# Count one-hots from bf16 tables with the repetition outside, and the inverse root of the degrees at the end of the first layer

## The diff under test

In `prepare`, the slots' high and low parts are copied to bf16 once, the two iota tables are laid out once in full (32 or 16 rows of 42 edge columns), and each one-hot is built with the 42 edge columns innermost and the 32 or 16 values outside. TensorE then reads each one-hot column with a step of 42 elements. `inverse_root` leaves `prepare` and is called on VectorE behind the loop of `gin_first`; the degrees and their square roots move to buffers that live through the kernel. `count_pass` is changed in the same way.

```diff
-        hot_hi = sb("hot_hi", [P, 2, CT * W, 32], BF16)
-        hot_lo = sb("hot_lo", [P, 2, CT * W, 16], BF16)
+        hi_b = sb("hi_b", [P, S * W], BF16)
+        lo_b = sb("lo_b", [P, S * W], BF16)
+        hi_at = sb("hi_at", [P, 32, CT * W], BF16)
+        lo_at = sb("lo_at", [P, 16, CT * W], BF16)
+        hot_hi = sb("hot_hi", [P, 2, 32, CT * W], BF16)
+        hot_lo = sb("hot_lo", [P, 2, 16, CT * W], BF16)
...
-                        ins = nc.tensor.matmul(bank[k][0:32, at:at + 16], hot_hi[:, u, j, :], hot_lo[:, u, j, :],
+                        ins = nc.tensor.matmul(bank[k][0:32, at:at + 16], hot_hi[:, u, :, j], hot_lo[:, u, :, j],
                                                start=w == 0, stop=w == W - 1)
...
+                nc.vector.tensor_copy(hi_at[:, :, :].rearrange("p a (s w) -> p a s w", w=W),
+                                      iota_hi[:, :, :].rearrange("p w a -> p a w").unsqueeze(2).to_broadcast([P, 32, CT, W])
+                                      ).then_inc(chain_c, 1)
+                nc.vector.tensor_copy(lo_at[:, :, :], wide(iota_lo[:, :], CT * W)).then_inc(chain_c, 1)
                 dve.wait_ge(near_in, 16 * (G + 2))
...
+                nc.vector.tensor_copy(hi_b[:, :], hi_i[:, :]).then_inc(slots_ready, 1)
+                nc.vector.tensor_copy(lo_b[:, :], lo_i[:, :]).then_inc(slots_ready, 1)
+                dve.wait_ge(slots_ready, NB + 4)
                 for k in range(NCH):
                     u = k % 2
                     if k >= 2:
                         dve.wait_ge(tiles_counted, (k - 1) * CT)
                     at = slice(k * CT * W, (k + 1) * CT * W)
-                    nc.vector.tensor_tensor(
-                        hot_hi[:, u, :, :].rearrange("p (s w) a -> p s w a", w=W),
-                        hi_i[:, at].rearrange("p (s w) -> p s w", w=W).unsqueeze(3).to_broadcast([P, CT, W, 32]),
-                        iota_hi[:, :, :].unsqueeze(1).to_broadcast([P, CT, W, 32]), ALU.is_equal).then_inc(hot_ready, 1)
-                    nc.vector.tensor_tensor(
-                        hot_lo[:, u, :, :], wide(lo_i[:, at], 16),
-                        iota_lo[:, :].unsqueeze(1).to_broadcast([P, CT * W, 16]), ALU.is_equal).then_inc(hot_ready, 1)
+                    nc.vector.tensor_tensor(hot_hi[:, u, :, :], hi_b[:, at].unsqueeze(1).to_broadcast([P, 32, CT * W]),
+                                            hi_at[:, :, :], ALU.is_equal).then_inc(hot_ready, 1)
+                    nc.vector.tensor_tensor(hot_lo[:, u, :, :], lo_b[:, at].unsqueeze(1).to_broadcast([P, 16, CT * W]),
+                                            lo_at[:, :, :], ALU.is_equal).then_inc(hot_ready, 1)
...
-                dve.wait_ge(root_ready, 1)
-                inverse_root(nc, dve, c, deg, sqdeg, rs0, d, 9 + NB + 7)
...
                 run_pipeline(dve, sh, step, -2, S)
+                inverse_root(nc, dve, c, c["deg"], c["sqdeg"], rs0, root_step, 0)
```

More of the change, by code:

```diff
@@ L176, in graph_kernel @@
             "rsdeg": sb("rsdeg", [P, sh.S * T]),
+            "deg": sb("deg", [P, sh.S * T]),
+            "sqdeg": sb("sqdeg", [P, sh.S * T]),
             "sp_passed": ctx.enter_context(nc.semaphore("sp_passed")),
@@ L259, in prepare @@
         counts = sb("counts", [32, S, 16], BF16)
-        deg = sb("deg", [P, S * T])
-        sqdeg = sb("sqdeg", [P, S * T])
-        rs0 = sb("rs0", [P, S * T])
         pad_src = sb("pad_src", [1, sh.PAD], I32)
@@ L394, in _ @@
                 act.wait_ge(deg_ready, NB)
-                nc.scalar.activation(sqdeg[:, :], deg[:, :], ACT.Sqrt).then_inc(root_ready, 1)
+                nc.scalar.activation(c["sqdeg"][:, :], c["deg"][:, :], ACT.Sqrt).then_inc(root_ready, 1)
                 act.wait_ge(bias_in, 16)
@@ L429, in _ @@
                     if s == 0:
-                        pe.wait_ge(slots_ready, NB + 2)
+                        pe.wait_ge(slots_ready, NB + 4)
                     k, at, u = s // BT, (s % BT) * 16, s // CT % 2
@@ L491, in _ @@
                                                in1=within[:, G:G + 2], op0=ALU.mult, op1=ALU.add).then_inc(chain_c, 1)
-                dve.wait_ge(chain_c, 1)
+                dve.wait_ge(chain_c, 3)
                 nc.vector.tensor_scalar(start_c[:, 0:2], later[:, 0:2], starts[:, 0:1], None, ALU.add).then_inc(start_ready, 1)
@@ L545, in _ @@
                 nc.vector.tensor_copy(srcs_c[:, :, :], run_c[:, 0, :, :]).then_inc(chain_c, 1)
-                dve.wait_ge(chain_c, 2)
+                dve.wait_ge(chain_c, 4)
                 nc.vector.tensor_scalar(lo_c[:, :, :], keys_c[:, :, :], 0.0, None, ALU.is_ge).then_inc(chain_c, 1)
-                dve.wait_ge(chain_c, 4)
+                dve.wait_ge(chain_c, 6)
                 for k in range(5):
@@ L551, in _ @@
                                                    in1=lo_c[:, k, :], op0=ALU.is_lt, op1=ALU.mult).then_inc(chain_c, 1)
-                dve.wait_ge(chain_c, 9)
+                dve.wait_ge(chain_c, 11)
                 nc.vector.scalar_tensor_tensor(out=held_c[:, :, :], in0=keys_c[:, :, :], scalar=1.0, in1=in_c[:, :, :],
@@ L558, in _ @@
                     dve.wait_ge(spread_done, b + 1)
-                    nc.vector.tensor_scalar(deg[:, b * SB * T:(b + 1) * SB * T], bank[b][:, 0:SB * T], 1.0, None,
+                    nc.vector.tensor_scalar(c["deg"][:, b * SB * T:(b + 1) * SB * T], bank[b][:, 0:SB * T], 1.0, None,
                                             ALU.add).then_inc(deg_ready, 1)
@@ L620, in count_pass @@
         hot_c = sb("hot_c", [EP, 8, NCOL], BF16)
-        deg = sb("deg", [P, NCOL])
-        sqdeg = sb("sqdeg", [P, NCOL])
-        rs0 = sb("rs0", [P, NCOL])
         bank = [ctx.enter_context(nc.psum_tensor(f"n_pb{i}", [P, 512], F32)) for i in range(len(SPLITS))]
         made, dst_in, split, hot_ready, counted = sem("made"), sem("dst_in"), sem("split"), sem("hot"), sem("counted")
-        deg_ready, root_ready, d = sem("deg"), sem("root"), sem("dve")
+        deg_ready, root_ready = sem("deg"), sem("root")
         with nc.Block() as block:
@@ L707, in _ @@
                     for n, (lo, hi) in enumerate(SPLITS):
-                        nc.vector.tensor_scalar(deg[:, lo:hi], bank[n][:, 0:hi - lo], 1.0, None,
+                        nc.vector.tensor_scalar(c["deg"][:, lo:hi], bank[n][:, 0:hi - lo], 1.0, None,
                                                 ALU.add).then_inc(deg_ready, 1)
                     dve.wait_ge(root_ready, 1)
-                    inverse_root(nc, dve, c, deg, sqdeg, rs0, d, 0)
                 with dve.Else():
@@ L960, in gin_first @@
         hout = sb("hout", [P, 2, T, DH])
+        rs0 = sb("rs0", [P, S * T])
         psT = [ps("psT0"), ps("psT1")]
@@ L970, in gin_first @@
                                                   sem("a_lo"))
-        b_done, b_read = sem("b_done"), sem("b_read")
+        b_done, b_read, root_step = sem("b_done"), sem("b_read"), sem("root_step")
         with nc.Block() as block:
```

## The computation

```python
h = relu(layernorm(x))                                   # (100000, 128)
agg = segment_sum(h[src], dst)                           # GIN layer 1, then layer 2 alike
h1 = relu(relu((h + agg) @ W1a + b1a) @ W1b + b1b)       # 256 wide
x = x + (relu((h1 + segment_sum(h1[src], dst)) @ W2a + b2a) @ W2b + b2b)
h = relu(layernorm(x))
deg = 1 + number of edges that end in the node
r = rsqrt(deg)
for W, b in ((W1, b1), (W2, b2)):                        # two GCN layers
    h = relu(r * (segment_sum((h * r)[src], dst) + h * r) @ W + b)
return x + h
```

## Where the time went without the edit

| what | value |
|---|---|
| time, median of 3 runs | 4061.25 us (4056.85 to 4061.9) |
| profiled execution: its own time / its span | 4068.08 us / 4066.3 us |
| busy over the span: PE / DVE / ACT / POOL | 93% / 82% / 65% / 56% |
| mean granted clock of TensorE | 0.992 |
| window 50 to 100 us: PE / DVE / ACT / POOL busy | 25.07 / 48.16 / 5.77 / 10.31 us |
| window 300 to 400 us: PE / DVE / ACT / POOL busy | 99.64 / 92.46 / 66.22 / 45.78 us |

### Its profile

The page is one execution under the profiler, slowest core; times in us unless marked ns, Lnnn a source line. Parts: engine busy times, 40 slices in busy tenths (PEclk is TensorE's granted clock), DMA queues, the critical chain, the costliest instruction groups (busy, mean ns, idle before and its releaser), DMA issues. The chain is left out here.

```text
span 4066.3 us, 103217 instructions
## 1 busy us (share of the span) xinstructions
PE 3778.2 (93%) x24956; PEld 3257.4 (80%) x24956; DVE 3336.3 (82%) x11458; ACT 2629.6 (65%) x5989; POOL 2271.3 (56%) x2607
## 2 busy tenths in 40 slices
PE   2799999999999899999999999997989897888888
PEld 2688888888888788888888888886777776777777
DVE  6899999999999788888888888885656665877877
ACT  0566666666666589999999999995555553222222
POOL 4444444444444354555555454544777776777776
PEclk9999999999999999999999999998999999999999
DMA  1344444444444477777877777775777776999998
GB/s 30 120 149 150 148 152 151 149 151 149 154 148 152 139 229 251 248 251 250 252 249 251 248 250 250 250 244 173 218 219 218 219 218 218 296 288 286 292 291 269
DMA packets 392051, 851.05 MB, mean 209 GB/s; under 512 B 70527, under 2 KB 71940, under 8 KB 391970
## 3 DMA queue, kind: packets, MB, share of 16 engines
q1 hardware_dynamic: 310664, 667.95, 47.0%
q0 software_dynamic: 79360, 181.48, 19.3%
q10 hardware_dynamic: 1978, 1.06, 0.1%
HBM read 542.09 MB, written 308.51 MB: 209 GB/s over the span
## 5 line engine op out<-in xcount | busy, mean ns | idle before, releaser
L1463 POOL DMA_INDIRECT c_gat<-g_rows,c_ix x980 | 959.1, 979 | 368.8 <-issue 265.4
L1222 POOL DMA_INDIRECT b_gat<-h,b_ix x588 | 633.8, 1078 | 272.7 <-POOL b_ix L1219 150.3
L1485 DVE SCALAR_TENSOR_TENSOR c_v<-c_psZ,rsdeg,bg_sb 128x128 f32<-128x128 f32 x1568 | 441.5, 344 | 375.3 <-PE c_psZ L1548 369.0
L1007 POOL DMA_INDIRECT a_xg<-in_x_dram,a_ix x588 | 560.8, 954 | 278.4 <-POOL a_ix L1004 153.3
L1512 ACT ACTIVATE c_sums<-c_psT 128x512 f32<-128x512 f32 x392 | 234.3, 598 | 652.3 <-PE c_psT L1540 649.6
L1540 PE MATMUL c_psT<-c_hot,c_gat 128*128 128x364 f32 (+5 forms) x2352 | 611.4, 394 | 0.0
L1090 ACT ACTIVATE a_xn<-a_xg,a_nmr,a_rstd 128x128 f32<-128x128 f32 x784 | 323.6, 483 | 363.3 <-DVE a_rstd L1053 363.3
L1540 PEld LDWEIGHTS c_psT<-c_hot,c_gat 128*128 128x128 f32 x2352 | 415.9, 191 | 132.0 <-issue 74.9
L47 PE MATMUL a_psB<-w_hi,a_at_lo 128*128 128x256 f32 x1568 | 505.7, 323 | 0.0
L49 PE MATMUL a_psB<-w_hi,a_at_hi 128*128 128x256 f32 x1568 | 441.4, 281 | 0.0
L48 PE MATMUL a_psB<-w_lo,a_at_hi 128*128 128x256 f32 x1568 | 441.0, 281 | 0.0
(11 more groups left out here) (178 smaller groups left out, 9996.3 us busy)
## 6 DMA issues: line engine op xcount, KB each, us to landing
h<-a_hout SPq DMA_DIRECT2D x196, 512.0 KB, 3.1
b_own<-h SPq DMA_DIRECT2D x196, 512.0 KB
c_own<-g_rows SPq DMA_DIRECT2D x392, 256.0 KB, 3.4
x<-b_xs SPq DMA_DIRECT2D x196, 256.0 KB, 2.0
g_rows<-b_hn SPq DMA_DIRECT2D x196, 256.0 KB, 3.5
g_rows<-c_res SPq DMA_DIRECT2D x196, 256.0 KB
c_xs<-x SPq DMA_DIRECT2D x196, 256.0 KB
a_xg<-in_x_dram SPq DMA_DIRECT2D x195, 256.0 KB, 3.6
```

Source lines behind the costliest of these rows:

```text
L1007: pool.indirect_dma_start(xg[:, q, T + w, :], None, x, bass.IndirectOffsetOnAxis(ap=ix[:, q, w:w + 1], axis=0)).then_inc(gath_loaded[q], 16)
L1222: pool.indirect_dma_start(gat[:, r, w, :], None, h1, bass.IndirectOffsetOnAxis(ap=ix[:, r, w:w + 1], axis=0)).then_inc(gath_loaded[r], 16)
L1463: pool.indirect_dma_start(gat[:, p // 2, k, :], None, g, bass.IndirectOffsetOnAxis(ap=ix[:, here, w:w + 1], axis=0)).then_inc(gath_loaded[ ...
L1485: ins = nc.vector.scalar_tensor_tensor(out=v[:, p, t, :], in0=psZ[p][:, t * D:(t + 1) * D], scalar=c["rsdeg"][:, ds(s * T + t, 1)], in1=bi ...
```

## Measured

About level: a run takes 0.18% less time than it did.

The changed kernel takes 4050.91 us (median of 11 runs, 4047.80 to 4054.01) against 4057.35 us (11 runs, 4054.06 to 4062.38) for the kernel before: ratio 0.9982, 95% interval 0.9973 to 0.9990. That is 6.4 us less, a third of the 20 us that were forecast. The profiled execution of the changed kernel is 4047.93 us long, that of the kernel before 4068.08 us, so the two traces differ by 20 us where the medians differ by 6.4 us, and the lengths of their long loops are to be read with care.

A forecast was written before the change was run, and what follows sets the result against it. The prediction took VectorE to bound the kernel where the change acts; 13 us from the count's turns, less 0.9 us of casts, plus 8 us from the inverse root gave about 20 us, so 4041 us, between 4031 and 4056.

The forecast's parts named there:

- The one-hots at the doubled rate: In the count: VectorE's new two-byte, step-one one-hots take some 0.8 and 0.4 us, from 1.55 and 0.85 us.
- TensorE's 1.29 us becomes the turn, saving 13 us: In the count's loop: the turn falls from 2.24 us to about 1.3 us, over 14 turns, saving about 13 us.
- strided reads at twice the cost: In the count: TensorE's strided weights and columns take twice as long; only the root's 7 us are left, 4054 us.
- The casts of the slots to bf16, 0.9 us: In `prepare`: two added casts of 588 elements on the path cost about 0.9 us together, by the copy's rate.
- The two table copies that vanish in VectorE's wait for a gather: In `prepare`: the two table copies go ahead of the wait for a gather and should vanish in it.
- The inverse root, 8 us gained and nothing paid: End of `prepare`: its 8.0 us all go; behind the loop of `gin_first`, VectorE's 10.51 us of idle time holds it.

## Review

### Why the prediction was wrong

The main cause: **the layout that doubles VectorE's rate makes TensorE load its weights at a step of 84 bytes, with which a product takes 62.4 ns instead of some 27 ns, so TensorE became what bounds the count.** A turn of the count (VectorE makes the one-hots of 14 tiles, TensorE multiplies them in 42 products) takes 2.61 us, where it took 2.24 us and 1.3 us were forecast. Of the 6.4 us that the kernel gained, the first stage gives only 1.3; the rest is what moving the tiles of the later loops, by making two buffers long-lived, was measured to be worth, within the noise.

The parts, by when the first layer starts in the trace and by the total; each total against the kernel before on the same chip:

| what was changed | first layer starts | against before | total against before | total beyond the first stage |
|---|---|---|---|---|
| nothing | 114.83 us | | | |
| all of the change | 113.52 us | -1.3 us | -6.4 us | -5.1 us |
| inverse root moved alone | 106.43 us | -8.4 us | -14.3 us | -5.9 us |
| one-hots alone | 121.79 us | +7.0 us | -2.1 us | -9.1 us |
| an unused buffer that moves the later tiles | 114.49 us | -0.3 us | -7.6 us | -7.3 us |
| the change with the one-hots in groups of 6 edge columns, so read with a step of 6 elements instead of 42 | 103.52 us | -11.3 us | -22.9 us | -11.6 us |

In the first stage the parts add up: +7.0 and -8.4 give -1.4, and -1.3 was measured. The 7.0 us are a count that is 6.3 us longer and starts 0.7 us later. The intervals leave each total open by 4 to 7 us either way, so the differences within the last column are not shown.

**The one-hots at the doubled rate: right.** They were forecast at 0.8 and 0.4 us and took 0.86 and 0.50 us, a little over the forecast. The Trainium skill, "VectorE: DVE Perf Modes", "What auto-detection actually checks", gives two elements a cycle for 16-bit tensors at step one; the trace agrees: the 672 elements that the larger one-hot has more than the smaller cost 0.36 us (0.86 less 0.50) where they cost 0.70 us (1.55 less 0.85).

**TensorE's 1.29 us becomes the turn, saving 13 us: wrong, and this is the step that failed.** It took the 1.29 us of TensorE's burst of 42 products over from a trace in which each product's columns lay side by side. At a step of 42 elements a product takes 62.4 ns instead of some 27 ns (1.29 us less the 0.17 us that one product takes, over 42). Two kernels tell which operand it is: with only the weights strided a product takes 61.8 ns, with only the moving columns strided 42 products take 1.58 us, 0.29 us more than with both contiguous. How long the step is matters too: with both operands at 6 elements, 12 bytes, a product takes 46.9 ns. The count got 6.3 us longer (36.71 us from first to last product against 30.4 us) where 13 us less were forecast. The prediction did name strided reads at twice the cost, but priced them at no loss, 4054 us: TensorE's 2.6 us is more than VectorE's old 2.24 us, and the turn is the longer of the two, so that by its own numbers that case loses 14 x 0.36, about 5 us, and gives 4059 us.

The Trainium skill, "SBUF — State Buffer", "Door 1: The DMA port swizzle (why `[64,N]` ≈ `[32,N]`)", says that reads which go to a new 16-byte line each time pay a penalty, and that bf16 can be read at a step of up to 8 elements for free. The first half agrees with the 62.4 ns at 84 bytes, though no run shows that the lines are the reason; the second does not hold here, with 46.9 ns at a step of 6 elements.

**The casts of the slots to bf16, 0.9 us: right.** The two start at 56.41 us and the first one-hot follows at 57.33 us, 0.92 us.

**The two table copies that vanish in VectorE's wait for a gather: wrong by 1.0 us.** VectorE had the time, GpSimd did not. Timeline of GpSimd and of VectorE (start, length, engine, line, instruction), kernel before:

```profile
17.54 1.39 POOL L328 DMA_INDIRECT near<-targets,row_i  x1 [0.31 <-issue]
19.24 0.96 POOL L328 DMA_INDIRECT near<-targets,row_i  x1 [0.30 <-issue]
28.12 1.23 DVE L484 TENSOR_TENSOR less<-near,base 98x1024 f32<-98x1024 int32 x1 [10.05 <-DMA near<-targets,row_i]
```

The changed kernel:

```profile
17.54 2.58 POOL L331 DMA_INDIRECT near<-targets,row_i  x1 [0.31 <-issue]
20.42 0.95 POOL L331 DMA_INDIRECT near<-targets,row_i  x1 [0.31 <-issue]
18.00 0.84 DVE L486 COPY hi_at<-iota_hi 128x1344 bf16<-128x1344 bf16 x1
18.77 0.49 DVE L489 COPY lo_at<-iota_lo 128x672 bf16<-128x672 bf16 x1
29.16 1.23 DVE L491 TENSOR_TENSOR less<-near,base 98x1024 f32<-98x1024 int32 x1 [9.90 <-DMA near<-targets,row_i]
```

The gather that GpSimd was issuing while the copies ran took 2.58 us instead of 1.39 us, and all eight gathers end a good microsecond later, so that VectorE goes on at 29.16 us instead of 28.12 us. With small tables (192 and 96 elements, copied in 0.24 and 0.22 us, in the kernel with groups of 6 edge columns) the same gather takes 1.61 us, and VectorE goes on at 28.20 us. The Trainium skill, "SBUF — State Buffer", "SBUF: two separate sides", says that a VectorE copy in a mode that uses two ports locks GpSimd out of the shared port pair, and with it the writing of DMA descriptors; the delay in this trace agrees, but in which mode the copies ran it does not show.

**The inverse root, 8 us gained and nothing paid: right.** Moved alone to the end of the first layer, it lets that layer start 8.4 us earlier, and at its new place the gap between the two layers' VectorE work is 10.66 us against 10.51 us.

**What the prediction left out: where the tiles lie.** The degrees and their roots became long-lived, and every tile allocated later moved by 6,272 bytes a partition. One unused buffer of that size in the kernel before, with no instruction changed, takes 7.6 us off the total (ratio 0.9977, 0.9968 to 0.9986). It shows most in `gin_second`, where TensorE gets through 2480 products in 400 us instead of 2463 to 2470. Moved tiles and the first stage together come to about -9 us, and -6.4 us (interval about -11 to -4) was measured; the runs do not settle that more closely. The change with its tiles in their old places was not run; its first stage alone is worth 1.3 us. So it is luck that the 4050.91 us lie between the predicted 4031 and 4056 us, and near the 4054 us of the case of doubled reads. Two things brought them there that the prediction had no part in: the moved tiles, and a kernel before that takes 4057.35 us over eleven runs where the first three gave 4061.25 us.

### What to carry to other kernels

When a layout is changed for the engine that writes a tile, price the engine that reads it anew: its time in the old trace holds only for the old access pattern, above all where it loads many small weights. Here the new layout for the moving operand alone, with the weights left contiguous, let the first layer start at 103.88 us, 9.6 us earlier than the whole change did. The turn of a two-buffer loop is the longer of the two sides, so a consumer that was idle 42% of the time (0.95 of 2.24 us) has less than a factor of two to give. And a change that allocates or frees a long-lived buffer can move the tiles of every later stage; to know what the change itself is worth, compare it with the old kernel plus an unused buffer of the same size.

### What the runs showed of the hardware

- A bf16 product with 32 weight columns and 16 moving columns took some 27 ns with both contiguous, 46.9 ns with both at a step of 12 bytes, 62.4 ns with both at 84 bytes, and 61.8 ns with the weights alone at 84 bytes, all at the full clock of 2.4 GHz. With the moving columns alone at 84 bytes, 42 products took 1.58 us instead of 1.29 us.
- Moving the later tiles by 6,272 bytes a partition changed what TensorE got through in a loop that keeps it busy all the time by 0.4 to 0.7% (2480 or 2481 products in 400 us against 2463 to 2470). Which operand's address does it is open.
- VectorE copies of bf16 tables held up an indirect DMA that GpSimd was issuing: 2.58 us instead of 1.39 us for copies of 0.84 and 0.49 us, and 1.61 us for copies of 0.24 and 0.22 us.
